# A gated recurrence: the inter-chunk factor in four matmuls, the router behind the rows, another order of evictions

## What was changed

The selecting matrix of the factor takes the two terms in one product: `rows` gets a second half (partitions 64 to 127) that holds, for each chunk, the value at the end of the chunk before, repeated 128 times, written by a second VectorE copy; `sel_q` holds minus one there. In a batch's last step TensorE does the router's group directly behind the input's transposes, and x1's transposes ahead of the second decay group. ScalarE evicts x1's transposes ahead of the second decay matrix in every step, and in the last step the input's transposes ahead of the first.

```diff
-    sel_q = sb("sel_q", [P, 2, KC, P], BF16)
+    sel_q = sb("sel_q", [P, KC, P], BF16)
...
-                nc.tensor.matmul(o, sel_q[:, 0, k, :], src[:, c * P:(c + 1) * P], start=(k == 0), stop=False)
-                mm = nc.tensor.matmul(o, sel_q[:, 1, k, :], src[:, c * P - 1:c * P].broadcast_to([P, P]),
-                                      start=False, stop=(k == KC - 1))
+                mm = nc.tensor.matmul(o, sel_q[:, k, :], src[:, c * P:(c + 1) * P], start=(k == 0), stop=(k == KC - 1))
...
             if valid(g + 8) and last:
                 turn_hat(g + 8)
+            if order.gate_key(g, 1) and last:
+                gate_group(order.gate_key(g, 1))
             if valid(g + 1):
                 log_decay(g + 1, 0)
             if valid(g) and not last:
                 updates(g)
             if valid(g + 8) and not last:
                 turn_hat(g + 8)
-            if order.gate_key(g, 1):
+            if order.gate_key(g, 1) and not last:
                 gate_group(order.gate_key(g, 1))
+            if valid(g - 3) and last:
+                turn_x1(g - 3)
             if valid(g + 1):
                 log_decay(g + 1, 1)
             if order.gate_key(g, 2):
                 gate_group(order.gate_key(g, 2))
-            if valid(g - 3):
+            if valid(g - 3) and not last:
                 turn_x1(g - 3)
...
+            if valid(g + 8) and g % 4 == 3:
+                put_hat(g + 8)
             if valid(g + 1):
                 decay_matrix(g + 1, 0)
-            if valid(g + 8):
+            if valid(g + 8) and g % 4 < 3:
                 put_hat(g + 8)
...
+            if valid(g - 3):
+                put_x1(g - 3)
             if valid(g + 1):
                 decay_matrix(g + 1, 1)
-            if valid(g - 3):
-                put_x1(g - 3)
...
-            vec.tensor_copy(sel_q[:, 0, :, o], m4[:, e, :, o])
-            vec.tensor_scalar(sel_q[:, 1, :, o], m4[:, e, :, o], -1.0, None, ALU.mult)
+            vec.tensor_copy(sel_q[0:64, :, o], m4[0:64, e, :, o])
+            vec.tensor_scalar(sel_q[64:P, :, o], m4[0:64, e, :, o], -1.0, None, ALU.mult)
...
-                vec.tensor_copy(rows[p][0:64, :], sm_ps[0:64, 0:256].bitcast(BF16)).then_inc(sm_read, 1)
+                read = sm_ps[0:64, 0:256].bitcast(BF16)
+                vec.tensor_copy(rows[p][0:64, :], read)
+                vec.tensor_copy(rows[p][64:P, P:].rearrange("p (c s) -> p c s", c=NC - 1),
+                                read[:, P - 1:S - 1:P].unsqueeze(2).broadcast_to([64, NC - 1, P])).then_inc(sm_read, 1)
```

## What the kernel has to compute

```python
log_f = jax.nn.log_sigmoid(fg)
cs = jnp.cumsum(log_f, axis=-1)
diff = cs[..., :, None] - cs[..., None, :]
log_D = jnp.where(mask, diff, -jnp.inf) + ig[..., None, :]
max_log_D = jnp.max(log_D, axis=-1, keepdims=True)
D = jnp.exp(log_D - max_log_D)
C = jnp.einsum('bhsd,bhtd->bhst', qh, kh) / jnp.sqrt(dh) * D
normalizer = jnp.maximum(jnp.abs(C.sum(-1, keepdims=True)), jnp.exp(-max_log_D))
h = jnp.einsum('bhst,bhtd->bhsd', C / (normalizer + EPS), vh)
# head norm of h, times out_w, added to x: x1; then router, experts, output norm
```

## Baseline

| what | value |
|---|---|
| time, median of three runs | 1780.27 us (1777.38 to 1780.46) |
| profiled execution | 1781.02 us, span 1779.1 us |
| TensorE matmul busy | 1570.8 us (88%) |
| VectorE busy | 1319.1 us (74%) |
| GpSimd busy | 1229.6 us (69%) |
| ScalarE busy | 1218.2 us (68%) |
| 600 to 1100 us: TensorE, VectorE, ScalarE, GpSimd busy | 471.20, 395.15, 368.95, 366.48 of 500 us |
| granted TensorE clock, 600 to 1100 us | 1.00 |

### One profiled run, no edit

The page is one execution under the profiler, slowest core; times in us unless marked ns, Lnnn a source line. Parts: engine busy times, 40 slices in busy tenths (PEclk is TensorE's granted clock), DMA queues, the critical chain, the costliest instruction groups (busy, mean ns, idle before and its releaser), DMA issues. The chain is left out here.

```text
span 1779.1 us, 58688 instructions
## 1 busy us (share of the span) xinstructions
PE 1570.8 (88%) x22095; PEld 1253.7 (70%) x22095; DVE 1319.1 (74%) x2794; ACT 1218.2 (68%) x3031; POOL 1229.6 (69%) x1235
## 2 busy tenths in 40 slices
PE   4899999999999999999999999689999778788884
PEld 3677777777777777777777777489999754444441
DVE  2578878877877877887787787768775437787888
ACT  3677777777777777777777776423334279999995
POOL 1477777677777777767777777667887347777665
PEclk9899999999999999999999999889999989999998
DMA  6132223322223222332222311274565256777787
GB/s 221 37 107 94 91 91 95 100 96 91 91 97 103 91 91 91 98 100 94 91 91 97 103 38 38 91 253 134 156 201 148 65 108 166 200 204 204 202 226 196
DMA packets 82022, 217.73 MB, mean 122 GB/s; under 512 B 13136, under 2 KB 14544, under 8 KB 72784
## 3 DMA queue, kind: packets, MB, share of 16 engines
q1 hardware_dynamic: 71504, 180.42, 33.5%
q0 software_dynamic: 10240, 33.56, 6.5%
HBM read 146.82 MB, written 67.11 MB: 120 GB/s over the span
## 5 line engine op out<-in xcount | busy, mean ns | idle before, releaser
L315 POOL TENSOR_TENSOR rec_hn<-rec_hn,rec_out_w 128x512 f32<-128x512 f32 x128 | 199.6, 1560 | 180.4 <-DVE rec_hn L741 180.4
L293 POOL TENSOR_TENSOR rec_hrs<-rec_harg,rec_minus_half 128x8 f32<-128x8 f32 x128 | 253.8, 1983 | 10.0
L539 ACT ACTIVATE rec_d<-rec_l_ps 128x512 f32<-128x512 f32 x256 | 150.4, 588 | 41.7 <-PE rec_l_ps L447 41.3
L707 DVE TENSOR_TENSOR rec_c<-rec_s_ps,rec_d 128x512 f32<-128x512 f32 x256 | 164.7, 685 | 16.9 <-PE rec_s_ps L423 16.6
L1005 PE MATMUL exp_q_ps<-exp_wqkv,exp_rows_t 128*128 128x192 f32 x1024 | 177.1, 327 | 0.0
L1337 POOL TENSOR_TENSOR out_x_half<-out_x_half,ln_b 128x512 f32<-128x512 f32 x104 | 131.7, 1272 | 61.3 <-DVE out_z L1517 60.8
L956 POOL DMA_INDIRECT exp_x_rows<-x_scratch,rowid x128 | 136.0, 1063 | 45.7 <-issue 25.5
L1005 PEld LDWEIGHTS exp_q_ps<-exp_wqkv,exp_rows_t 128*128 128x128 f32 x1024 | 165.4, 190 | 0.3 <-ACT exp_rows_t L1065 0.2
L1065 ACT ACTIVATE exp_rows_t<-exp_t_ps 128x512 f32<-128x512 f32 x128 | 69.4, 594 | 140.2 <-PE exp_t_ps L993 140.1
L761 DVE TENSOR_TENSOR rec_x_ring<-rec_x_ring,rec_hn 128x512 f32<-128x512 f32 x128 | 88.7, 693 | 100.2 <-POOL rec_hn L315 99.8
L467 PE MATMUL rec_o_ps<-rec_v_one,rec_c 128*64 128x65 f32 x4096 | 152.0, 226 | 7.5 <-DVE rec_c L707 7.2
(11 more groups left out here) (218 smaller groups left out, 4498.6 us busy)
## 6 DMA issues: line engine op xcount, KB each, us to landing
rec_x_ring<-in_x SPq DMA_DIRECT2D x128, 256.0 KB, 2.9
rec_ctx_ring<-in_ctx SPq DMA_DIRECT2D x128, 256.0 KB, 3.0
x_scratch<-rec_x_ring SPq DMA_DIRECT2D x128, 256.0 KB, 2.0
out_x_half<-x_scratch SPq DMA_DIRECT2D x104, 256.0 KB, 5.0
out<-out_x_half SPq DMA_DIRECT2D x104, 256.0 KB, 4.5
exp_wqkv<-in_wqkv SPq DMA_DIRECT2D x4, 1536.0 KB, 8.5
v_all<-x_scratch SPq DMA_DIRECT2D x24, 256.0 KB, 5.1
out<-v_all SPq DMA_DIRECT2D x24, 256.0 KB, 4.5
```

What stands on the lines that cost most here:

```text
L293: nc.gpsimd.tensor_tensor(hrs[:, G % 2], harg[:, G % 2], mhalf[:], ALU.pow).then_inc(hrs_done, 1)
L315: nc.gpsimd.tensor_tensor(h, h, w8[:], ALU.mult).then_inc(hw_done, 1)
L539: nc.scalar.activation(dst[:].rearrange("p k s -> p (k s)"), l_ps[:], ACT.Exp).then_inc(l_read, 1)
L707: vec.tensor_tensor(cmat[e][:].rearrange("p k s -> p (k s)"), s_ps[e][:], dmat[e][:].rearrange("p k s -> p (k s)"), ALU.mult).then_inc(c_d ...
```

## On the chip

The edit cost 0.71% of the run time.

The changed kernel takes 1792.89 us (1790.93 to 1795.16) against 1780.27 us: ratio 1.0071, 95% interval 1.0055 to 1.0088, some 12.6 us slower, 0.39 us a batch. 1753 us was predicted.

A forecast was written before the change was run, and what follows sets the result against it. The prediction took TensorE to bound the recurrence, up to about 1,100 us. Matmuls saving 21 us plus evictions saving 27 us, less 21 us lost in the last step, gave 27 us, so 1753 us; range 1737 to 1771.

The forecast's parts named there:

- copy and order together: Last step of a batch: second copy of the rows and TensorE's new order, net 0.65 us a batch, 21 us lost.
- TensorE bounds the recurrence: Up to about 1,100 us: TensorE hardly ever idle, other engines run on what it hands them, some 34 us a batch.
- Four matmuls less save 21 us.: Inter-chunk factor, three steps of four: four matmuls fewer at 56 ns, 0.67 us a batch, 21 us; the chain behind moves up.
- The evictions gain 27 us.: TensorE's waits for x1's transposes: eviction ahead of the decay matrix ends about 0.59 us sooner; 0.85 us a batch, 27 us.
- The second copy adds 0.35 us to the path.: Last step: the router's group waits for the rows to be read, now with a second copy, 0.35 us more.
- The three terms of the last step: Last step: second copy 0.35 us, x1 wait 0.4 us, less decay buffer wait 0.15 us; net given as 0.65 us.
- x1's transposes will wait 0.4 us for x1, and the decay buffer's wait of 0.15 us goes.: Last step: TensorE reaches x1's transposes 0.4 us before x1 is written; the 0.15 us decay buffer wait disappears.
- The way to the other side that was named: Eviction gains nothing, last step loses 0.85 us a batch: 27 us lost against 21 won, about 1786 us; slower: 0.06.

## Looking back

### Why the prediction was wrong

The main cause: the second copy of the rows (0.55 us, 32 times) stands between TensorE's rows transposes and the groups that follow them. With that copy moved behind the release of the rows, and nothing else of the change undone, the kernel took 1777.3 us, 2.7 us less than the kernel before on the same chip instead of 12.6 us more: the copy on the path costs 15.3 us. What was to pay for it largely did not arrive, as two of a batch's four steps do not go by TensorE.

The measured parts, added in order, against the kernel before: ScalarE's new order alone -9.6 us; TensorE's new order in the last step on top of it +14.6 us; the four matmuls with the copy off the path -7.7 us (from +5.0 to -2.7); the copy on the path +15.3 us; together +12.6 us. The prediction had -27 us for the evictions, -21 us for the matmuls and +21 us for copy and order together, which measured +29.9 us. So of the 39.6 us between forecast and result, 17.4 are the evictions' gain and 13.3 the matmuls' gain that did not arrive, and 8.9 a cost that was larger. Added in another order the parts would come out otherwise: with the copy on the path TensorE's order costs only 5.1 us.

- "TensorE bounds the recurrence" was the step that failed. TensorE was busy for 94% of the time from 600 to 1100 us, and the few waits looked like the only slack. But from the gates group in step 0 to the end of the second `rec_c` product (scores times decay) in step 2 a chain over VectorE, ScalarE and GpSimd sets the pace. In the batch shown that part took 17.77 us before and 17.78 after, with 0.5 us less TensorE work in it (0.8 us in the records, of which 0.16 us in each of its two halves is a missing record). Steps 1 and 2 together took 16.97 to 17.11 us on the mean in all eight kernels measured, whether TensorE did four or eight matmuls there.
- "Four matmuls less save 21 us." The factor's group became 0.22 us shorter in each of three steps, as counted: from the first of them to the next group's first matmul it was 602.61 to 603.15 us before, and 609.29 to 609.60 us after. Only what falls into step 0, ahead of the gates, can count, 7 us by that measure; 7.7 us was measured. The argument that the work behind moves up with them was wrong for steps 1 and 2: in step 1 the cumulative sum waits for the log sigmoid, whose start was set in step 0, and in step 2 the product waits for `rec_c`.
- "The evictions gain 27 us." Alone they gained 9.6 us. The wait did shrink from 30.8 to 7.5 us, but step 1's part became a wait for the log sigmoid. In the last step of the changed kernel the context's transposes start 0.5 us earlier, the rows 0.38 us (4.08 us after the step's first score matmul before, 3.70 us after), and VectorE's copy of them 0.22 us, as VectorE is then still at the sum of squares (until 603.17 us) and a short operation behind it.
- "The second copy adds 0.35 us to the path." It took 0.55 us for 384 columns, longer than the first with 512 (0.41 us); it repeats each of three values 128 times. This term was too small by 0.2 us a batch, 6 us in all. (The three terms of the last step, 0.35 and 0.4 less 0.15 us, also add up to 0.60 us a batch, 19 us, and not to the 0.65 us and 21 us that the sum used.)
- "x1's transposes will wait 0.4 us for x1, and the decay buffer's wait of 0.15 us goes." Both parts were wrong, and their costs nearly the same. The transposes of one step take the x1 row that was written a step earlier: they began at 605.96 without a wait while the x1 row of that step was being written until 606.26. The decay buffer's wait grew to 0.40 us: between the two decay groups now stand 0.6 us of transposes, where 1.1 us of router stood, and ScalarE's read of the buffer takes 0.60 us. That the two came to the same 0.25 us was luck.
- The way to the other side that was named had x1's chain over GpSimd and VectorE taking up what TensorE saves, at about 1786 us. It was given a chance of 6%. A chain that takes it up is what was found, though it runs through the moments, the log sigmoid and the cumulative sum rather than through x1's transposes.

The Trainium skill (VectorE: DVE Perf Modes, Mode 2×_1P) says that two 16-bit elements go through a cycle only where the step is one. By its clock of 0.96 GHz an estimate is 0.40 us for 384 elements at one a cycle and 0.27 us for 512 at two, 0.13 us apart; the two copies measured 0.55 and 0.41 us, 0.14 us apart, which agrees.

What stays open: no kernel here shortened the chain itself, so how much it would give, and which of its links is the next limit, wasn't tried: that TensorE's work does not set steps 1 and 2 is shown by the kernels with four and with eight matmuls, that this chain does is read from the traces. That the order's cost is 14.6 us without the copy on the path and 5.1 us with it is measured; its split between the decay buffer and VectorE's queue is only read from the traces. The copy behind its release was not run with TensorE's old order, the combination that these parts point to.

### What to carry to other kernels

An engine that is 94% busy need not set the pace: cut the period at the events where it waits for others, and see whether another engine runs without a gap between the same events (a busy record there can itself last until a third engine is done, as two of VectorE's did). A step's saving counts only where it stands ahead of such an event and nothing else arrives later. A small copy whose signal releases the next group belongs behind that signal if only a later step needs it: here a copy of 0.55 us a batch on the path cost 15.3 us in all, and nothing that showed in the time a few instructions later.

### What the runs showed of the hardware

- A copy of 384 bf16 columns that repeats each of three values 128 times took 550 ns, a copy of 512 adjacent columns 407 ns, both out of PSUM: the shorter copy was the dearer one. A copy of 384 adjacent columns from SBUF to SBUF, right behind the one that releases the rows, took 0.73 us in 29 of 32 batches; it ended 0.11 us after a GpSimd operation in each of the 32 (at 596.18 us, the GpSimd operation at 596.07, in one of them), so its length says little of the copy itself.
- A matmul with 64 partitions behind one with 128 started 0.31 us after it; with 128 behind 128 it was 0.22 us. The matmul itself was no shorter (0.39 and 0.38 us). With 256 decay groups the kernel that used 64 partitions took 1784.5 us, the one that kept 128 took 1777.3 us.
- In the second of a batch's four steps a VectorE operation of 128x8 elements took 0.61 us, and 0.16 us in each other one; it ended 0.02 us after a GpSimd operation in every batch from 100 to 1100 us, in both kernels. One of 128x2 did the same, with 0.64 us against 0.25 us in the last step of the kernel before. Both read two operands from SBUF. The rows show that they end together; no run here separated the two engines.
- The trace's releaser can be the wrong one of two that end together. Before, x1's transposes in step 2 are said to wait for VectorE's write of x1, but they read the row of the step before; ScalarE's eviction of the input's transposes, which they do need, as both use the same PSUM buffer, ended at the same moment (626.31 and 626.30 us):

```profile
625.62 0.69 DVE L761 TENSOR_TENSOR rec_x_ring<-rec_x_ring,rec_hn 128x512 f32<-128x512 f32 x1 [0.58 <-POOL rec_hn L315]
...
625.70 0.60 ACT L521 ACTIVATE rec_q_t<-rec_tp_ps 128x512 f32<-128x512 f32 x1 [0.62 <-PE rec_tp_ps L356]
...
626.45 0.63 PE L356 MATMUL rec_tp_ps<-rec_ident,rec_x_ring 128*128 128x128 f32 x4 [0.21 <-DVE rec_x_ring L761]
```
